# Causal row maxima carried to their tokens by four on-chip transfers, and the feed-forward's square ahead of the split's last step

### What does this kernel compute?

```python
x = x + 0.5 * _L0_ffn_ref(_layernorm(x), ...)   # r * (square(relu(k)) @ W_v)
x = x + _L0_attn_ref(_layernorm(x), ...)        # the causal attention
x = x + 0.5 * _L0_ffn_ref(_layernorm(x), ...)
...
# inside _L0_attn_ref, 16 heads of 8 channels:
attn = jnp.einsum('bhqd,bhkd->bhqk', q, k) * scale
attn = jnp.where(causal, attn, -jnp.inf)
a = jnp.clip(attn, -100.0, 100.0)
m = jnp.max(a, axis=-1, keepdims=True)
e = jnp.exp(a - m)
p = e / (jnp.sum(e, axis=-1, keepdims=True) + 1e-06)
p = p + 1e-08
p = p / jnp.sum(p, axis=-1, keepdims=True)
out = jnp.einsum('bhqk,bhkd->bhqd', p, v)
```

### What was edited?

Before, the 128 x 32 row maxima went through one exponential where VectorE left them, two halves of query rows in the upper and the lower partitions and eight heads in each, and four products with slices of the identity put them beside the sums of their tokens in PSUM. Now SyncE issues four transfers from one buffer on the chip to another, each of 64 partitions with two rows of eight numbers, and ScalarE takes the exponential of what arrived; VectorE reads that from the buffer and no longer from PSUM. ScalarE's exponential stands one step later in its list, behind the exponentials of step 1, and waits for the transfers. On GpSimd the last step of the split, a subtraction of 128 x 512, is moved from before the feed-forward's square and sum to behind the mask of step 3.

```diff
+        tmax = sb("tmax", [P, NT, H])
-        emax = sb("emax", [P, NT, 2, HP])
+        emax = sb("emax", [P, NT, H])
...
+            def maxima_home(n):
+                sp.wait_ge(sem("row_maxima"), n + 1)
+                hold()
+                if not isinstance(n, int) or n >= 1:
+                    sp.wait_ge(sem("max_exps"), n)
+                    hold()
+                for s in range(2):
+                    for u in range(2):
+                        sp.dma_start(tmax[s * RH:s * RH + RH, :, u * HP:(u + 1) * HP],
+                                     rmax[u * RH:u * RH + RH, :, s, :]).then_inc(sem("maxima_home"), 16)
+
             def causal_round(n, p, half):
-                if isinstance(n, int) and n in (0, B - 1):
+                if isinstance(n, int) and n == 0:
                     return
-                causal_operands(n + 1, 1 - p, half)
+                maxima_home(n - 1)
+                if not isinstance(n, int) or n < B - 1:
+                    causal_operands(n + 1, 1 - p, half)
...
             causal_steps(sp, causal_round)
+            maxima_home(B - 1)
...
                 causal_keep(n, 2)
-                if parts_next:
-                    causal_last_parts(n + 1)
                 if first:
                     mix_square(mix1(n + 3))
                     mix_gate(mix1(n + 3))
                 causal_keep(n, 3)
+                if parts_next:
+                    causal_last_parts(n + 1)
...
             def max_exps(n):
-                act.wait_ge(sem("row_maxima"), n + 1)
-                act.activation(emax[:, :, :, :], rmax[:, :, :, :], ACT.Exp, bias=SHIFT).then_inc(sem("max_exps"), 1)
+                act.wait_ge(sem("maxima_home"), n * 64 + 64)
+                act.activation(emax[:, :, :], tmax[:, :, :], ACT.Exp, bias=SHIFT).then_inc(sem("max_exps"), 1)
...
                 causal_exps(n, 0)
-                if before:
-                    max_exps(n - 1)
...
                 causal_exps(n, 1)
+                if before:
+                    max_exps(n - 1)
                 causal_exps(n, 2)
...
                 pe.wait_ge(sem("fast_o_read"), b + 1)
-                pe.wait_ge(sem("max_exps"), b + 1)
-                sums_t()
-                for s in range(2):
-                    for u in range(2):
-                        last = mm(BACK_HEADS[s * RH:s * RH + RH, :, u * HP:(u + 1) * HP, HD + 1],
-                                  ident[:, u * RH:u * RH + RH], emax[:, :, s, :], start=False, stop=True,
-                                  tile_position=(0, s * RH), skip_group_check=True)
-                last.then_inc(sem("fast_o_t"), 1)
+                sums_t().then_inc(sem("fast_o_t"), 1)
...
             def causal_weights(b):
-                dve.wait_ge(sem("row_maxima"), b + 1)
+                dve.wait_ge(sem("max_exps"), b + 1)
...
-                s(stt(s_u[:, :, :], BACK_HEADS[:, :, :, HD + 1], DEN_EPS, s_sum[:, :, :], ALU.mult, ALU.add))
+                s(stt(s_u[:, :, :], emax[:, :, :], DEN_EPS, s_sum[:, :, :], ALU.mult, ALU.add))
```

### What did one profiled run look like?

The page is one execution under the profiler, slowest core; times in us unless marked ns, Lnnn a source line. Parts: engine busy times, 40 slices in busy tenths (PEclk is TensorE's granted clock), DMA queues, the critical chain, the costliest instruction groups (busy, mean ns, idle before and its releaser), DMA issues. The chain is left out here.

```text
span 1367.8 us, 36731 instructions
## 1 busy us (share of the span) xinstructions
PE 1217.5 (89%) x12275; PEld 781.6 (57%) x12275; DVE 920.0 (67%) x2874; ACT 842.2 (62%) x1549; POOL 533.9 (39%) x817
## 2 busy tenths in 40 slices
PE   4689899898759999999889988999899997999998
PEld 3456566566537777777544433444344443767876
DVE  3578888887746874677677745666766665677444
ACT  3467777776433344443677877899787885333543
POOL 6366766766430040401344433344333331032344
PEclk9799999999959999999999999999999999999999
DMA  6323323324204022111545544445434441001332
GB/s 162 93 66 93 97 58 104 92 64 106 53 7 139 3 76 84 55 32 52 142 120 155 151 126 113 144 137 141 126 111 126 122 119 39 1 28 41 102 115 85
DMA packets 113582, 125.77 MB, mean 92 GB/s; under 512 B 14988, under 2 KB 90020, under 8 KB 113450
## 3 DMA queue, kind: packets, MB, share of 16 engines
q1 hardware_dynamic: 110378, 117.82, 30.6%
q0 software_dynamic: 3072, 6.30, 1.5%
HBM read 79.89 MB, written 44.05 MB: 91 GB/s over the span
## 5 line engine op out<-in xcount | busy, mean ns | idle before, releaser
L1469 ACT ACTIVATE e_buf<-ps_q 128x1024 f32<-128x1024 f32 x192 | 196.9, 1026 | 58.0 <-PE ps_q L2194 57.7
L2207 PE MATMUL ps_o<-e_buf,v_st 128*32 128x256 f32 x3072 | 210.7, 393 | 5.1 <-POOL v_st L1081 4.2
L1469 ACT ACTIVATE e_buf<-ps_k 128x1024 f32<-128x1024 f32 x192 | 197.0, 1026 | 7.5 <-PE ps_k L2194 7.4
L2054 PEld LDWEIGHTS ps_o<-w,e_buf 128*128 128x128 f32 x1280 | 152.2, 193 | 13.1 <-issue 12.0
L2054 PE MATMUL ps_o<-w,e_buf 128*128 128x128 f32 x1280 | 158.4, 277 | 0.0
L2622 DVE TENSOR_REDUCE mx<-ps_q 128x10 f32<-128x640 f32 x128 | 104.9, 820 | 45.0 <-PE ps_q L1752 44.1
L1290 ACT ACTIVATE e_buf<-ps_k 128x768 f32<-128x768 f32 x128 | 103.0, 805 | 46.2 <-PE ps_k L1764 45.3
L2207 PEld LDWEIGHTS ps_o<-e_buf,v_st 128*32 128x32 f32 x3072 | 81.5, 110 | 76.6 <-issue 40.3
L940 POOL TENSOR_SCALAR_AFFINE_SELECT e_buf<-e_buf 128x512 f32<-128x512 f32 x128 | 85.6, 669 | 89.8 <-ACT e_buf L1290 86.9
L1385 ACT ACTIVATE e_buf<-ps_q,b_t 128x512 f32<-128x512 f32 x80 | 54.6, 685 | 90.5 <-PE ps_q L2046 86.7
L1385 ACT ACTIVATE e_buf<-ps_k,b_t 128x512 f32<-128x512 f32 x80 | 54.0, 685 | 71.0 <-PE ps_k L2046 67.6
(11 more groups left out here) (392 smaller groups left out, 2746.5 us busy)
## 6 DMA issues: line engine op xcount, KB each, us to landing
k_st<-scr_x SPq DMA_DIRECT2D x128, 256.0 KB
q_st<-scr_q SPq DMA_DIRECT2D x256, 96.0 KB
scr_q<-parts SPq DMA_DIRECT2D x64, 192.0 KB, 2.0
scr_x<-parts SPq DMA_DIRECT2D x48, 192.0 KB, 2.0
q_st<-scr_q SPq DMA_DIRECT2D x128, 64.0 KB
slots_in<-heads_out SPq DMA_DIRECT2D x3, 1536.0 KB
slots_out<-heads_out SPq DMA_DIRECT2D x18, 256.0 KB
heads_out<-slots_in SPq DMA_DIRECT2D x15, 256.0 KB
```

The source lines that it names most:

```text
L1469: act.activation(e_buf[g % 2][:, hp * 2 % HG:hp * 2 % HG + 2, :], (ps_q, ps_k)[hp % 2][:, :, :], ACT.Exp).then_inc(sem("fast_exp"), 1)
L2054: last = mm(ps_o[:, e % 2, t * P:(t + 1) * P], h_sb[e % 2][:, f, t * P:(t + 1) * P], w2[:, e * NF + f, :], start=f == 0, stop=f == NF - 1)
L2207: last = mm(ps_o[at:at + VW, p, low:low + T], v_st[p][:, kt, h, :], e_buf[g % 2][:, j, kt * T:(kt + 1) * T], start=g == 0 and kt == 0, sto ...
```

### How fast was the old version?

| what | value |
|---|---|
| time, median of 3 runs | 1375.23 us (1371.81 to 1378.19) |
| the profiled execution's own time | 1369.53 us |
| its span in the profile | 1367.8 us |
| PE (TensorE matmul) busy | 1217.5 us, 89% |
| DVE (VectorE) busy | 920.0 us, 67% |
| ACT (ScalarE) busy | 842.2 us, 62% |
| POOL (GpSimd) busy | 533.9 us, 39% |

### What did the forecast say?

The prediction took the PE, fewest gaps and in program order, to bound the 16 causal rounds. Square 13 us plus products 5 us made 18 us, less a third 12 us: 1363 us, range 1353 to 1374.

### What happened to the run time?

Slower: a run takes 0.86% more time than it did.

The changed kernel took 1385.71 us (median of 7 runs, 1377.43 to 1388.84), the kernel before 1371.81 us beside it. The ratio of the means of the runs is 1.0086, 95% interval 1.0063 to 1.011. By the medians it became slower by 14 us where 12 us less were forecast. The profiled execution of the changed kernel is the longest of its seven (1388.84 us) and has a span of 1387.1 us.

A forecast was written before the change was run, and what follows sets the result against it.

The forecast's parts named there:

- The square: Step 3 of the causal rounds: split's last step moved behind square and sum, 1.0 us in each of 13 rounds, 13 us.
- 6 us off: A third taken off the 18 us gain, for hardly any margin and GpSimd fuller in steps 3 and 4, leaving 12 us.
- The operands: Next round's operands in the causal rounds: issued a step later, with four steps of room; no cost counted.
- The products: Before exponential 2 in the causal rounds: 0.42 us of PE products removed, 0.35 us in 15 rounds, 5 us.
- The transfers: Row maxima in the causal rounds: four issues of 0.52 us, landing 2.0 us, at about 241.2, within ScalarE's idle time.
- The forecast way to a slower kernel: Transfers landing 3 us late hold exponential 2 for 2.2 us in 15 rounds, 33 us: 1390 us; chance of slower 0.10.

### Why was the prediction wrong?

**The square.** The prediction moved the split's last step behind square and sum and counted 1.0 us of TensorE's wait saved in each of 13 rounds, of eight steps each. The wait did go (10.8 to 2.6 us between 150 and 350 us), and ScalarE's exponential of step 4, of the steps 0 to 7, starts 1.06 us earlier in the round. The step that failed is that this counts for the round: the moved step now runs beside VectorE's normalising of the attention output, whose last product, into o_tok, takes 1.27 instead of 0.83 us. TensorE waits for it, from 70 to 400 us first in the kernel before and then in the changed one (us in total, times, longest):

```profile
PE ps_m L1682 <- DVE o_tok L2668: 0.3, 2, 0.2
```

```profile
PE ps_m L1697 <- DVE o_tok L2676: 9.8, 14, 0.7
```

By the exponential of step 5 the gain is gone. A round with full clock and without a wait for keys is 20.7 us long before and after. This is the main cause: with the moved step left out of the rounds the changed kernel took 1369.3 us instead of 1385.7 and its even round 19.92 us; with the step running in its new place and only the operands released early it took 1381.8 us and 20.69 us. Against the median of the kernel before beside each of them, the change is 13.9 us slower, the kernel without the step 1.3 us faster, and the one with early operands 11.3 us slower. So 15.2 us hang on the moved step, 12.6 of them on its running there. How much of these is VectorE's delay and how much GpSimd's own time for the step was not separated. The forecast had taken 6 us off, in part because GpSimd gets fuller in steps 3 and 4, but it named no engine that would wait for that. What is missing to the forecast with the step left out, 1.3 us won instead of 12, lies at the end of the stage and behind it (3.0 and 8.5 us in its trace).

**The operands.** The prediction gave the operands of the next round (queries and keys that go through DRAM and back) four steps of room. They have less than one. In the kernel before, with the operands alone started as late as the change starts them, TensorE waited 8.9 us for keys, the rounds took 321.3 instead of 310.7 us, and the kernel 1378.9 us, 8 us more than the 1370.7 us of the kernel before beside it. In the changed kernel the keys cost 4.6 us of waits. Between the split and the scores stand four issues towards DRAM, their landing, and eight issues back. In the kernel before the last issue, for the keys, ended at 252.26 us, 5.3 us ahead of the end of the round's maxima (257.56 us), and TensorE did not wait for keys in the next round. In the changed kernel it ended at 194.03 us, 2.9 us ahead (196.90 us), and TensorE waited 0.68 us. So the room was under the 2.4 us that were taken, and a step is 2.6 us long.

**The products.** They were counted at 0.35 us in 15 rounds. They give nothing: with GpSimd's order as before and the transfers alone the even round stays at 20.66 us, and TensorE's wait for the square grows from 16.6 to 17.2 us between 70 and 400 us. TensorE was not what bound steps 1 to 3; GpSimd's list from the mask of step 1 to the square was, and the time taken off TensorE became a longer wait. That list starts from the exponential of step 1, which stands ahead of the products, so ScalarE's idle time behind them was no sign of a gain.

**The transfers.** In the rounds they are on time, as forecast: an issue takes 0.62 us in the median (0.52 was counted), the last lands 1.8 us after its issue (2.0 was counted), and ScalarE waited for them in five rounds by 0.46 to 0.75 us. The forecast way to a slower kernel, landings 3 us late in every round, did not come. What the sum left out is the end of the stage, where no exponentials stand between the maxima and their use: ScalarE waited 4.19 us there, with the emptying of the sums queued behind, and the stage took 2.6 us longer from its last maxima to its end:

```profile
394.40 0.23 ACT L1315 ACTIVATE emax<-tmax 128x32 f32<-128x32 f32 x1 [4.19 <-DMA tmax<-rmax]
```

**Behind the stage.** The sum ended with the stage. The profiled executions differ by 8.4 us more in instructions that the change does not touch, and with the transfers alone and that wait at the end removed, the stage was as long as before (end at 407.64 against 407.70 us) while the kernel took 1378.8 against 1369.4 us. Part of it is TensorE's clock. What the mean granted clock lacks of 1.00, times the length, is 19.3 us behind the stage in the kernel before and 23.4 us in the changed one, so at most some 4 of the 8.4 us. Over whole runs the mean granted clock was 0.965 in 28 of the kernel before and 0.960 in 10 with the transfers alone. Why the clock falls more often was not found, nor what the rest is. That the transfers cost by being there at all stays possible: with the four issued beside the products and read by nobody, the kernel took 1378.2 against 1370.5 us, at a mean clock of 0.963 against 0.964.

Of the forecast the mechanism at the square held up to the next step; the sum missed what came after it, on VectorE, on SyncE, at the end of the stage and behind it. The forecast range of 1353 to 1374 us does not hold 1385.7 us.

### What carries over to other kernels?

When a piece of work is moved out of one wait, look at what runs beside it and behind it in its new place, on the engines that share a path with it: here 1.06 us won at one exponential were lost before the next. What looks like room, such as four steps for a chain of transfers, is to be measured by the whole chain of issues and landings before it is spent: here a start 2.5 us later was already too late. Time taken off an engine that is about to wait for another is no gain, and the end of a pipelined stage, where nothing covers a transfer, has to be counted by itself.

### What did the runs show of the hardware?

VectorE's product into o_tok, of two 128 x 256 operands, took 0.71 us beside a 0.77 us difference on GpSimd (with the split step left out), 0.83 us beside the 0.90 us sum (in the kernel before), and 1.27 us beside the 1.32 us split step (in the changed kernel). GpSimd had started first in all three, and the product ended 0.28 to 0.29 us behind the end of GpSimd's instruction. At the end of the stage of the changed kernel VectorE started first, by 0.06 us:

```profile
399.56 0.42 DVE L2676 TENSOR_TENSOR o_tok<-corr,s_rec 128x256 f32<-128x256 f32 x1
399.62 0.83 POOL L894 TENSOR_TENSOR mix<-mix 128x256 f32<-128x256 f32 x1 [3.54 <-ACT mix L1207]
```

There the product took 0.42 us, and GpSimd's square 0.83 us, which takes 0.61 us in the round of the changed kernel that starts at 238.79 us (at 246.87 us). The split step itself took 1.15 us in its old place and 1.32 us in the new one. The Trainium skill, SBUF — State Buffer, section "Who interferes with whom", states that a VectorE instruction with two inputs in SBUF contends with a GpSimd instruction that reads SBUF, and that the order of issue decides which of the two is held up; this trace agrees, with 0.42 against 1.27 us for the product and 0.61 against 0.83 us for the square.

The clock can fall behind a wait in one execution and not in another, for the same instructions. Behind the stage the changed kernel has this in its timeline of TensorE:

```profile
466.92 0.66 PE L1697 MATMUL ps_m<-ident,y 128*128 128x128 f32 x4 [1.95 <-DVE y L2584]
467.42 2.86 PE L2062 MATMUL ps_o<-w,e_buf 128*128 128x128 f32 x16
```

and the kernel before, at the same place:

```profile
456.26 0.66 PE L1682 MATMUL ps_m<-ident,y 128*128 128x128 f32 x4 [1.94 <-DVE y L2576]
456.75 1.95 PE L2054 MATMUL ps_o<-w,e_buf 128*128 128x128 f32 x16
```

The wait ahead is the same, 1.95 and 1.94 us, and the same 16 products take 2.86 and 1.95 us. The stretches of 4 us around them (busy time of PE, PEld, DVE, ACT and POOL with the number of instructions, then the granted clock, 1.00 being 2.4 GHz, and the DMA's share and rate), first of the changed kernel:

```profile
462.60:466.60 4.00, 2.37 (x10) 1.06 (x9) 3.71 (x23) 2.94 (x9) 0.00 (x0) 1.00 0.00 0
466.60:470.60 4.00, 3.68 (x36) 3.62 (x37) 3.75 (x20) 1.20 (x5) 0.00 (x0) 0.71 0.00 0
```

and of the kernel before:

```profile
451.70:455.70 4.00, 2.62 (x13) 1.31 (x11) 3.71 (x23) 2.70 (x8) 0.00 (x0) 1.00 0.00 0
455.70:459.70 4.00, 3.44 (x38) 3.14 (x39) 3.85 (x19) 1.43 (x5) 0.00 (x0) 1.00 0.00 0
```

A mean of 0.71 means that the clock was at the lower level of 1.2 GHz for a part of the stretch. What decides it between two executions that are alike up to there stays open.
